# Cross attention with the scores made twice: once for the maxima, once with the keys on the partitions

### What is the reference?

```python
def _L1_xattn_ref(q, k, v, mask, Wq, bq, Wk, bk, Wv, bv, Wo, bo):
    ...                                   # NUM_HEADS = 16, D_K = 16, NEG = -1e9
    qh = _split_heads(q @ Wq.T + bq)
    kh = _split_heads(k @ Wk.T + bk)
    vh = _split_heads(v @ Wv.T + bv)
    scale = 1.0 / jnp.sqrt(jnp.float32(D_K))
    scores = jnp.einsum('bhqd,bhkd->bhqk', qh, kh) * scale
    scores = jnp.where(mask == 0, jnp.float32(NEG), scores)
    probs = jax.nn.softmax(scores, axis=-1)
    attn = jnp.einsum('bhqk,bhkd->bhqd', probs, vh)
    out = attn.transpose(0, 2, 1, 3).reshape(q.shape[0], q.shape[1], D_MODEL)
    return out @ Wo.T + bo
```

### What does the change do?

The scores are made twice. First, per tile, with the tokens on the partitions, in four row groups (32 rows, 4 heads each, into four banks) and only for the maxima, six tiles ahead. GpSimd splits each maximum into three bf16 parts, TensorE turns them and ACT copies them, so that they lie as rows. Second, per unit (512 tokens, 4 heads: 16 units), with the keys on the partitions; four bf16 matmuls take the maximum off in PSUM. ACT's exponential reads PSUM, with the mask fill as its bias, and writes what the value matmuls read: the subtraction on DVE and the transposes of the probabilities are gone. Both kinds of scores take turns in a ring of three pairs of banks (0 to 5); bank 6 holds the mix, bank 7 the turned maxima and the turned mix. The projections of the queries are interleaved with the first score tiles. Two small operands are loaded in addition (a mask with the keys on the partitions, the fill on all 128 partitions).

The core of the diff; of the loop before, its own lines stand in the listing above (scores, turn, mix_values).

```diff
@@ cross_attention @@
+    RG = 4
+    PAIR = 2
+    SLOTS = KD * PAIR
+    UNITS = NG * SLOTS
     VW = 32
+    PARTS = 3
+    AHEAD = 6
+    TAIL_BANKS = [7, 0, 2, 4]
...
+        ring = []
+        for t in range(AHEAD - 1):
+            ring.append(("tile", t))
+        ring.append(("unit", 0))
+        ring.append(("tile", AHEAD - 1))
+        for n in range(UNITS):
+            if n + 1 < UNITS:
+                ring.append(("unit", n + 1))
+            if n + AHEAD < NT:
+                ring.append(("tile", n + AHEAD))
+        place = {item: 2 * i for i, item in enumerate(ring)}
+        def set_of(kind, n, half):
+            return (place[kind, n] + half) % 3
+        def wait_for_set(pe, kind, n, half):
+            i = place[kind, n] + half - 3
+            if i >= 0:
+                kind, n = ring[i // 2]
+                pe.wait_ge(peaked if kind == "tile" else exp_done, 2 * n + i % 2 + 1)
...
+            def scores(t):
+                b, g = t // QT, t // TPG
+                pe.wait_ge(q_done, KD * (g + 1))
+                banks = [2 * set_of("tile", t, r // 2) + r % 2 for r in range(RG)]
+                for r in range(RG):
+                    if r % 2 == 0:
+                        wait_for_set(pe, "tile", t, r // 2)
+                    pe.matmul(k.ps[:, banks[r], 0:SLOTS * C], fill_b[32 * r:32 * r + 3, :],
+                              hidden4[32 * r:32 * r + 3, b, :, :].rearrange("p s n -> p (s n)"), start=True, stop=True)
+                for kd in range(KD):
+                    for r in range(RG):
+                        rows = slice(32 * r, 32 * r + 32)
+                        last = pe.matmul(k.ps[:, banks[r], kd * PAIR * C:(kd + 1) * PAIR * C],
+                                         qt[rows, kd, t * P:(t + 1) * P], kb[rows, :, kd, b * C:(b + 1) * C],
+                                         start=False, stop=True, skip_group_check=True)
+                        if kd == KD - 1 and r % 2 == 1:
+                            last.then_inc(scored, 1)
+            def turn_peaks(t):
+                pe.wait_ge(peaks_split, t + 1)
+                if t >= TPG:
+                    pe.wait_ge(peaks_copied, t)
+                wait(pe, weighted, t - 2 * TPG - 1)
+                if t == 0:
+                    pe.wait_ge(q_done, KD * NG)
+                j = t % TPG
+                pe.matmul(k.ps[:, 7, j * P:(j + 1) * P], peak_parts[:, j, :, :].rearrange("p r n -> p (r n)"),
+                          ident_b[:, :], start=True, stop=True).then_inc(peaks_turned, 1)
+            def key_scores(n):
+                g, s = divmod(n, SLOTS)
+                b, (kd, j) = g * TPG // QT, divmod(s, PAIR)
+                tokens = slice(g * G, (g + 1) * G)
+                banks = [2 * set_of("unit", n, r // 2) + r % 2 for r in range(RG)]
+                for r in range(RG):
+                    if r % 2 == 0:
+                        wait_for_set(pe, "unit", n, r // 2)
+                    rows = slice(32 * r, 32 * r + 32)
+                    pe.matmul(k.ps[0:C, banks[r], :], kb[rows, j, kd, b * C:(b + 1) * C], qt[rows, kd, tokens],
+                              start=True, stop=False)
+                if s == 0:
+                    pe.wait_ge(peaks_copied, TPG * (g + 1))
+                for r in range(RG):
+                    rows = slice(32 * r, 32 * r + PARTS * SLOTS)
+                    last = pe.matmul(k.ps[0:C, banks[r], :], minus_one[rows, s, :], peak_t[rows, tokens],
+                                     start=False, stop=True)
+                    if r % 2 == 1:
+                        last.then_inc(key_scored, 1)
+            def mix_values(n):
+                g, s = divmod(n, SLOTS)
+                b, (kd, j) = g * TPG // QT, divmod(s, PAIR)
+                pe.wait_ge(exp_done, 2 * (n + 1))
+                wait(pe, mix_copied, n)
+                for r in range(RG):
+                    last = pe.matmul(k.ps[VW * r:VW * (r + 1), 6, :], va[:, b, kd * HP + PAIR * r + j, :], pt[:, n % 2, r, :],
+                                     start=True, stop=True)
+                last.then_inc(mixed, 1)
...
+            project(0)
+            project(1)
             pe.wait_ge(operands_done, 1)
+            for t in range(TPG):
+                scores(t)
+                project(t + KD)
+            project(TPG + 2)
+            project(TPG + 3)
+            scores(TPG)
+            for t in range(TPG):
+                turn_peaks(t)
+            key_scores(0)
+            scores(TPG + 1)
+            turn_peaks(TPG)
+            for n in range(UNITS):
+                if n + 1 < UNITS:
+                    key_scores(n + 1)
+                if n + AHEAD - 1 < NT:
+                    turn_peaks(n + AHEAD - 1)
+                mix_values(n)
+                if n + AHEAD < NT:
+                    scores(n + AHEAD)
+                if n >= SLOTS:
+                    turn_mix(n - SLOTS)
+            for t in range(NT - TPG, NT):
+                turn_mix(t)
...
+        def _(pool):
+            own = Steps(pool, split_own)
+            pool.memset(peak_parts[:, :, :, :], 0.0).then_inc(parts_zeroed, 1)
+            pool.wait_ge(parts_zeroed, 1)
+            for t in range(NT):
+                j = t % TPG
+                parts = [peak_parts[:, j, :, x * SLOTS:(x + 1) * SLOTS] for x in range(PARTS)]
+                pool.wait_ge(peaked, 2 * (t + 1))
+                wait(pool, peaks_turned, t - TPG + 1)
+                own.did(pool.tensor_copy(parts[0], peak[:, j, :, :]))
+                own.wait()
+                own.did(pool.tensor_tensor(peak_rest[:, :, :], peak[:, j, :, :], parts[0], ALU.subtract))
+                own.wait()
+                own.did(pool.tensor_copy(parts[1], peak_rest[:, :, :]))
+                own.wait()
+                pool.tensor_tensor(parts[2], peak_rest[:, :, :], parts[1], ALU.subtract).then_inc(peaks_split, 1)
+                pool.wait_ge(peaks_split, t + 1)
...
+            def highest(t, half):
+                n = 2 * t + half
+                dve.wait_ge(scored, n + 1)
+                if half == 0:
+                    wait(dve, peaks_split, t - TPG + 1)
+                bank = 2 * set_of("tile", t, half)
+                dve.tensor_reduce(peak[:, t % TPG, 2 * half:2 * half + 2, :],
+                                  k.ps[:, bank:bank + 2, 0:SLOTS * C].rearrange("p r (s n) -> p r s n", n=C),
+                                  AX, ALU.max).then_inc(peaked, 1)
...
-            def shift(t, half):
-                heads = slice(half * HALF * HB, (half + 1) * HALF * HB)
-                dve.wait_ge(scored[half], t + 1)
-                s = k.ps[:, half * HALF:(half + 1) * HALF, 0:HB * C].rearrange("p a (h n) -> p a h n", n=C)
-                dve.tensor_reduce(peak[:, t % 2, heads].rearrange("p (a h) -> p a h", h=HB), s, AX, ALU.max).then_inc(peaked, 1)
-                dve.wait_ge(peaked, 2 * t + half + 1)
-                wait(dve, p_turned, NBK * (t - 2))
-                dve.tensor_tensor(pr[:, t % 3, heads, :].rearrange("p (a h) n -> p a h n", h=HB), s,
-                                  peak[:, t % 2, heads].rearrange("p (a h) -> p a h", h=HB).unsqueeze(3)
-                                  .to_broadcast([P, HALF, HB, C]), ALU.subtract).then_inc(shifted[half], 1)
...
+            for t in range(AHEAD):
                 for half in range(2):
+                    highest(t, half)
+            for n in range(UNITS):
+                if n + AHEAD < NT:
+                    for half in range(2):
+                        highest(n + AHEAD, half)
+                if n >= SLOTS:
+                    weight(n - SLOTS)
+            for t in range(NT - TPG, NT):
+                weight(t)
...
-            def exponential(t, half):
-                heads = slice(half * HALF * HB, (half + 1) * HALF * HB)
-                act.wait_ge(shifted[half], t + 1)
-                act.activation(pr[:, t % 3, heads, :].rearrange("p h n -> p (h n)"),
-                               pr[:, t % 3, heads, :].rearrange("p h n -> p (h n)"), ACT.Exp).then_inc(exp_done[half], 1)
-            def copy_turned(t, a):
-                n = NBK * t + a
-                act.wait_ge(p_turned, n + 1)
-                wait(act, mixed, t - 1)
-                act.activation(pt[:, t % 2, a * HB:(a + 1) * HB, :].rearrange("p h n -> p (h n)"),
-                               k.ps[0:C, 4 + n % 2, :], ACT.Copy).then_inc(pt_done, 1)
...
+            def copy_peaks(t):
+                j = t % TPG
+                act.wait_ge(peaks_turned, t + 1)
+                act.activation(peak_t[:, t * P:(t + 1) * P], k.ps[:, 7, j * P:(j + 1) * P], ACT.Copy).then_inc(peaks_copied, 1)
+            def exponential(n, half):
+                b, h = n // SLOTS * TPG // QT, 2 * n + half
+                act.wait_ge(key_scored, h + 1)
+                if half == 0:
+                    wait(act, mixed, n - 1)
+                bank = 2 * set_of("unit", n, half)
```

(182 more changed lines are left out.)

### Where does the old version spend its time?

The page is one execution under the profiler, slowest core; times in us unless marked ns, Lnnn a source line. Parts: engine busy times, 40 slices in busy tenths (PEclk is TensorE's granted clock), DMA queues, the critical chain, the costliest instruction groups (busy, mean ns, idle before and its releaser), DMA issues. The chain is left out here.

```text
span 1716.2 us, 37930 instructions
## 1 busy us (share of the span) xinstructions
PE 1434.4 (84%) x12896; PEld 1036.1 (60%) x12899; DVE 997.3 (58%) x2203; ACT 955.9 (56%) x1897; POOL 162.3 (9%) x416
## 2 busy tenths in 40 slices
PE   5789999999999958998256788689997539999992
PEld 3257777777777755566014552265566339999992
DVE  5568888888888835544898654464544413333233
ACT  2479999999999913554473445234552013333330
POOL 0001111111111100002000000020002331111110
PEclk8889999999999979999558898799998569999997
DMA  4310000001001032000000000032002511111114
GB/s 131 121 36 25 22 28 26 20 27 28 21 24 28 11 124 78 1 1 4 15 0 19 12 2 0 1 143 89 1 4 72 177 64 37 37 37 37 35 35 156
DMA packets 59581, 74.28 MB, mean 43 GB/s; under 512 B 12804, under 2 KB 47276, under 8 KB 59500
## 3 DMA queue, kind: packets, MB, share of 16 engines
q1 hardware_dynamic: 52716, 56.63, 10.6%
q0 software_dynamic: 4672, 14.50, 2.5%
q10 hardware_dynamic: 2112, 2.10, 0.4%
HBM read 50.30 MB, written 22.88 MB: 43 GB/s over the span
## 5 line engine op out<-in xcount | busy, mean ns | idle before, releaser
L659 DVE CUSTOM_DVE_ANT_0 probs_sb<-banks,decay_sb 128x1024 f32<-128x1024 f32 x256 | 308.2, 1221 | 43.5 <-PE banks L578 22.4
L706 ACT ACTIVATE probs_sb<-probs_sb,shift_sb 128x1024 f32<-128x1024 f32 x256 | 294.7, 1151 | 18.0 <-POOL shift_sb L563 16.2
L588 PEld LDWEIGHTS banks<-ident_sb,probs_sb 128*128 128x128 f32 x2048 | 238.4, 141 | 55.0 <-issue 24.6
L588 PE MATMUL banks<-ident_sb,probs_sb 128*128 128x128 f32 x2048 | 267.8, 274 | 0.9 <-ACT probs_t_sb L521 0.8
L521 ACT ACTIVATE probs_t_sb<-banks 128x512 f32<-128x512 f32 x384 | 214.8, 597 | 4.1 <-PE banks L588 2.3
L578 PE MATMUL banks<-k_stack_sb,q_stack_sb 96*128 96x512 bf16 x512 | 156.9, 389 | 13.9 <-DMA k_stack_sb<-k_parts 10.7
L603 PE MATMUL banks<-probs_t_sb,v_head_sb 128*32 128x128 f32 x4096 | 151.2, 277 | 0.7 <-ACT probs_t_sb L521 0.7
L1743 PEld LDWEIGHTS banks<-slots_xt_sb,tile_w_sb 128*128 128x128 f32 x1248 | 146.2, 193 | 1.9
L1743 PE MATMUL banks<-slots_xt_sb,tile_w_sb 128*128 128x128 f32 x1248 | 146.4, 276 | 0.0
L1755 PE MATMUL banks<-experts_w_sb,xt_sb 128*128 x624 | 141.2, 379 | 1.3 <-issue 1.3
L1789 ACT ACTIVATE slots_xt_sb<-banks 128x256 f32<-128x256 f32 x39 | 15.0, 384 | 213.6 <-PE banks L1729 213.6
(11 more groups left out here) (278 smaller groups left out, 2052.9 us busy)
## 6 DMA issues: line engine op xcount, KB each, us to landing
experts_w_sb<-in_L_ffn_W SPq DMA_DIRECT2D x16, 1024.0 KB, 12.0
q_stack_sb<-q_parts SPq DMA_DIRECT2D x192, 32.0 KB, 1.7
k_stack_sb<-k_parts SPq DMA_DIRECT2D x192, 32.0 KB, 1.8
slots_x<-zeros_sb POOLq DMA_DIRECT2D x1, 5031.0 KB, 21.2
slots_x_sb<-slots_x SPq DMA_DIRECT2D x39, 129.0 KB, 2.0
xt_sb<-outputs_y SPq DMA_DIRECT2D x8, 512.0 KB, 6.1
q_parts<-parts_sb SPq DMA_DIRECT2D x8, 384.0 KB, 3.0
k_parts<-parts_sb SPq DMA_DIRECT2D x8, 384.0 KB, 3.8
```

What stands on the lines that cost most here:

```text
L588: last = pe.transpose(k.ps[:, 4 + half, j * P:(j + 1) * P], pr[:, s % 4, (half * TPG + j) * P:(half * TPG + j + 1) * P], k.ident[:, :])
L659: dve.tensor_tensor_reduce(out=pr[:, s % 4, :], in0=scores, in1=decay[:, off:off + S], scale=1.0, scalar=-3.0e38, op0=ALU.mult, op1=ALU.ma ...
L706: act.activation(pr[:, s % 4, :], pr[:, s % 4, :], ACT.Exp, bias=shift[:, s % 8:s % 8 + 1], accum_out=sums[:, (s // TPG) % 4, s % 4:s % 4 ...
```

### What were the times without the change?

| | |
|---|---|
| time, median of 3 | 1709.93 us |
| the profiled execution: its own time, its span | 1718.02 us, 1716.2 us |
| TensorE matmul busy (PE) | 1434.4 us, 84% |
| TensorE weight load busy (PEld) | 1036.1 us, 60% |
| VectorE busy (DVE) | 997.3 us, 58% |
| ScalarE busy (ACT) | 955.9 us, 56% |
| GpSimd busy (POOL) | 162.3 us, 9% |
| mean granted TensorE clock | 0.904 |

### Faster or slower?

Run time went down by 2.7%.

The kernel takes 1666.15 us (median of 4 runs, 1659.75 to 1673.95) against 1712.49 before, measured beside it: a ratio of 0.9731, 95% interval 0.9674 to 0.9787. The four runs' mean granted clocks are 0.861 and 0.864 in the two slower ones, 0.878 and 0.879 in the two faster ones, where the kernel before has 0.904 in its profile; the profile after is of the slowest run, at 0.861.

The account below looks back on a forecast made before the run. Neither engine alone but the ring of three bank pairs was to set about 4.8 us per unit, 77 us for sixteen; 679 + 77 + 4 = 760 against 792 saves 32 us per attention, 64 in all: 1648 us, 1622 to 1682.

Parts of the forecast that it names:

- two attentions of 32 us less each: In both cross attentions: the output projection comes at 760 us against 792, saving 32 us per attention, 64 in all.
- Row groups overlap: Key and token scores: assumed to overlap like column groups; otherwise a unit takes 8.2 us, the kernel 1735; slower had 0.06.
- TensorE's work in a unit: Attention loop: key scores 1.1 us, values 0.9, token scores 0.7, turns 0.5; 3.2 us, about 4 with drains.
- A period of 4.8 us, set by the ring of three bank pairs: Attention loop: key scores, exponentials, token scores and a maximum in turn set about 4.8 us per unit, 77 us for sixteen.
- all sixteen units were priced alike: Attention loop: about 4.8 us for every unit, 77 us for sixteen.
- All prices at granted clock 1.00: Attention loop: TensorE was 105 of 110 us busy at granted clock 1.00 before; the estimate named no lower clock.

### Why was the prediction right, and which step failed?

The prediction said 1648 us, two attentions of 32 us less each (64 us off the 1709.93 before would be 1646), and the kernel takes 1666, 46 less than before. It named the direction and the mechanism of the gain, and it missed the clock.

- **Row groups overlap: right.** The prediction assumed that matmuls in different row groups run at the same time, as those in column groups did. At full clock the eight instructions of the key scores (512 columns each) take 1.10 us in the trace after; one after the other, at the 0.43 us that a query instruction takes, they would need 3.4. That is 3.1 times as fast. The Trainium skill gives 3.07 times for four row groups of 32 rows and 512 columns (TensorE: Matmul & The Clock Gate, section "Measured speedup vs the span model"); the trace agrees.
- **TensorE's work in a unit (512 tokens, 4 heads: as much as a tile of 128 tokens with 16 heads), about 4 us: right at full clock.** With the turn of the maxima moved behind the value matmuls, and ScalarE's copy of the turned maxima between the two exponentials, a unit took 4.12 us, and over six such units PE was busy 24.70 of 24.76 us. The tile before took 7.37, at the same granted clock of 1.00. This is the main cause of the gain: four row groups work at once, and the transposes of the probabilities are gone. No run takes the two shares apart.
- **A period of 4.8 us, set by the ring of three bank pairs: 5.18, and not by the ring.** With the clock at 1.00, units with token scores came 5.18 us apart. The missing term is the split of the maxima on GpSimd: TensorE has the turn of the maxima in its program right behind the key scores and waited 0.58 us for it in the units at full clock. The same ring ran a unit in 4.12 us once the order was changed. On the other side all sixteen units were priced alike, though the last ones, which have no token scores, come 2.83 us apart at full clock.
- **All prices at granted clock 1.00, because the loop before had it: wrong, and the step that failed.** In the trace after, the clock is 0.50 for 80 us of the first attention and 48 us of the second, and a unit then takes 6.8 to 6.9 us, with TensorE busy throughout and no wait left. The predicted attention of about 105 us, from the first query matmul to the output projection (136.8 less 32), came out at 122 and 112.

That the forecast came as near as 18 us is in part luck, as the last two errors pull in opposite directions. From the first value matmul to the last the two loops took 87.8 and 78.4 us. Ten periods of 5.18 and five of 2.83 make 66, where the prediction's 4.8 makes 72. So the lower clock cost some 34 us in the two loops, an estimate from these rows, and the 12 us by which the two loops were priced too high at full clock hid part of them.

What takes the clock down was narrowed by changing the waits, and is not settled. With TensorE's 1.46 us wait ahead of the first exponential filled with matmuls, the loop ran its first units at clock 1.00, and the clock fell all the same; the kernel took 1656.6 us. With a full-array matmul in each unit's wait as well, the profiled loops kept 1.00, each attention took 107 us with the added work in it, and the kernel took 1649.5 us. With the turn of the maxima and its copy moved instead, so that the wait for GpSimd was gone and no work was added to the units, the first loop kept 1.00 and the second kept it but for its last 6 us, a unit took 4.12 us, and the kernel took 1620.6 us, 0.9458 of the kernel before. So the same matmuls can hold the clock when they follow each other in another order. That the short waits themselves bring it down is not shown: in the kernel with the moved turn the first four units of a loop had a wait of 0.60 us each, for an exponential, and the clock stayed at 1.00. Both changes also put more matmuls into each microsecond, and no run separates the two.

So the main cause of the outcome is that the change cuts TensorE's work for 128 tokens from 7.37 us to about 4, and the main cause of the shortfall is that TensorE ran much of both loops at its lower clock, where the same work takes 6.9 us. By the ratios to the kernel before (some 1712 us, measured beside each group of runs), the filled wait and the order inside the unit are together worth 47 us (0.9731 to 0.9458), and the order alone 33 us of them (0.9651 to 0.9458): more than the whole shortfall of 18 us. These 33 us are not all clock. A unit at full clock is 1.06 us shorter by the order (5.18 to 4.12), which makes some 21 us in the ten units of each loop that have token scores, an estimate; the rest would be the clock.

The Trainium skill tells of a kernel that cycles through PSUM banks and whose short idle moments between groups of matmuls move the clock down and up again (TensorE: Matmul & The Clock Gate, section "A second HAM failure mode: psum-queue depth-cycling"). The trace agrees in part: waits of 0.58 us stood ahead of the fall, but waits of 0.60 us in shorter units did not bring it, and here the clock, once down, stayed down for up to 80 us.

What brings the clock back up is open. In the first attention it rose at about 762 us, among the last units, which have no token scores; in the second it rose at about 1205 us, in the middle of the loop.

### What carries over to other kernels?

A change that replaces an engine's work with less work also creates waits, and the clock of the old loop is no promise for the new one: price a new loop at both clock levels, and look at the granted clock of the stretch before any duration. An operand that comes through two other engines (maximum on VectorE, split on GpSimd) belongs in TensorE's program as late as its first reader allows; here two moved blocks, the turn and its copy, were worth more than the prediction's whole error.

### What did the runs show of the hardware?

- PE recorded as busy for 80.00 of 80 us did not keep, or regain, the higher clock: it was granted 0.50 all that time. In this trace a full record of PE did not tell the clock level.
- The clock fell in a loop whose units of 5.18 us hold one wait of 0.58 us and shorter ones, and held over four units of 4.13 us with a wait of 0.60 us each; a single wait of 2.01 us instead of 1.01 ahead of the loop made the kernel no slower (1659.1 and 1668.7 us).
- A matmul of 32 rows ran beside the matmuls of the other row groups and so shortened TensorE's wait by 0.15 us only (0.58 to 0.43), where the same columns on 128 rows closed it.
